# One 512-column exponent product for both sequences, with ten rows a row group

## The chip, the cores and the metric

The kernel runs on one core of one Trainium2 chip. The metric is device time in microseconds (us) of one execution, smaller is better. TensorE multiplies matrices and is written PE in the profile (PEld is its loading of the stationary operand); ScalarE is ACT, VectorE is DVE, GpSimd is POOL, and SyncE is SP, which here does nothing but issue DMA transfers.

## The reference

The input is `x` of four sequences with 256 tokens of 512 channels each. A layer norm feeds two branches, and the result is `x + s * g`:

- `s` is a Mamba2 block. An input projection gives a gate, a convolved and SiLU-activated `x`, `B` and `C`, and one `dt` for each of 128 heads. The scan runs in two chunks of 128 tokens a sequence. With `dA = dt * A` and `cs = cumsum(dA)` along a chunk, a head's decay matrix is `Lmat[l, s] = exp(cs[l] - cs[s])` for `s <= l`, and zero above. `Ydiag = (C B^T * Lmat) (x dt)`; the state that the first chunk hands to the second gives a further block, whose exponents are of the same form. Then gate, group RMS norm and output projection.
- `g` is the SiLU of a mixture of 16 experts, two of them chosen a token.

What the change touches is the making of the exponents `cs[l] - cs[s]`: for a pair of heads and a pair of sequences, three blocks of them (within the first chunk, from the first chunk to the second, within the second chunk), each 128 x 128 for each head and sequence.

## The kernel before, in words

Every engine has its own instruction list, written out by hand with semaphores; nothing is reordered by a planner. After a prologue (layer norm, router, experts, `dt` and the cumulated sums) the scan runs over eight head groups (`g`), two halves each (`half`, two of the four sequences), and eight steps a half (`s`), in each of which one pair of heads is at work. The eight groups run in a hardware loop with the first and last turns written out. All large products are split into a high and a low part of fp32r operands, so one product of 128 x 128 by 128 x 512 is three instructions (`product`, L454 to L457).

A *unit* below is one call of `exponents` (L593 to L607) for one pair of heads and one half: 8 x 2 x 8 = 128 units. A step on PE is: a gate block of the projection, another projection block, the transposes of `x` (`x_turn`, L614), the scan's own products (`scan`, L625 and L629), then the exponents of the pair two steps ahead (L604), then another projection block or a share of the output projection. So exponents stand between the scan and a projection, at the end of a step where `s` is 5.

The exponents come out of PE as a product whose contraction is very short. For block `blk` the rows lie on partitions from `32 * blk` on. `rowt` holds in its first two rows the high and low part of `cs` along the columns, for two heads (h) of two sequences (b); its further rows are constants, -1 where the row belongs to that head and zero elsewhere. `colt` holds ones in its first two rows and in the further rows the high and low part of `cs` along the stationary side. Six rows do for two heads of one sequence: 2 + 2 parts x 2 heads. A sequence has its own stationary operand (`colt[n % 2][rows, b, :]`), so there are two times three products of 256 columns. The three blocks lie on three different row groups of PE and go to three different PSUM banks (`seg[:, blk, :]`).

ScalarE (`decays`, L849 to L858) turns each unit's `seg` into exponentials as soon as `segs` is raised, VectorE multiplies them with the masked `C B^T` (L1257), and the scan uses them two steps later.

`rowt` and `colt` are double buffered by `n % 2`. Their changing rows come by DMA from `cs_scr`, a scratch in HBM that the prologue fills (L343 to L348). SP's list in a step is: the weights' pieces (`load_piece`, L376, each waiting for a slot of a ring of four), then the six small loads of the pair three steps ahead (`load_exponents`, L378 to L390), which wait until the exponents of two pairs earlier are done. The constant rows come from the constants by L327 (to `selrow`) and VectorE's copies at L1085 and L1204; `rowt` is used by the router's expert weights before that (`sel_f`).

Of the kernel before, what the change touches and what calls it, by code (L numbers as in the profile page):

```python
# [9 lines left out]
F32 = mybir.dt.float32  # L10
F32R = mybir.dt.float32r
U32 = mybir.dt.uint32

P = 128
# [3 lines left out]
NH, HD = 128, 64  # L18
# [5 lines left out]
NE, FI = 16, 56  # L24
NF = NE * FI // P
# [105 lines left out]
    return counted(*before)[n]  # L131

C_ID, C_TRI, C_NGT, C_A, C_IOTA, C_SEL, CW = 0, 128, 512, 640, 768, 784, 1296
ROWS = 6
CS = 3


def constants():
    c = np.zeros((P, CW), np.float32)
    i = np.arange(P)  # L140
    le = (i[:, None] <= i[None, :]).astype(np.float32)
    c[:, C_ID:C_ID + P] = np.eye(P)
    c[:, C_TRI:C_TRI + 3 * P] = np.concatenate([le, np.ones((P, P)), le], 1)
    c[:, C_NGT:C_NGT + P] = -(i[:, None] > i[None, :]).astype(np.float32)
    c[:, C_A:C_A + NH] = -(np.arange(NH) + 1)
    c[:, C_IOTA:C_IOTA + NE] = np.arange(NE)

    sel = np.zeros((P, 2, 256), np.float32)
    for part in range(2):
        for h in range(2):  # L150
            for blk in range(3):
                sel[32 * blk + 2 + 2 * part + h, h, :] = -1.0
    c[:, C_SEL:] = sel.reshape(P, 512)
    return c

# [5 lines left out]
def build(nc, hid, wstream, wdt, cparams, dtb, rw, consts, sel, out):  # L161
    with ExitStack() as ctx:
        def sb(name, shape, dt=F32):
            return ctx.enter_context(nc.sbuf_tensor(name, shape, dt))

        def psum(name, shape):
            return ctx.enter_context(nc.psum_tensor(name, shape, F32))

        def sem(name):
            return ctx.enter_context(nc.semaphore(name))  # L170

        cs_scr = nc.dram_tensor("cs_scr", [3, 2, NH, 4, P], F32).ap()
        dt_scr = nc.dram_tensor("dt_scr", [P, G, P], F32).ap()
        gate_scr = nc.dram_tensor("gate_scr", [T, H], F32).ap()

# [13 lines left out]
        part = sb("part", [P, 4, H])  # L191
        bc = sb("bc", [P, 2, H])
        gm = sb("gm", [P, 2, 2, 3 * P])
        conv = sb("conv", [P, 2, H])
        selrow = sb("selrow", [2 * 32 + ROWS, H])
        thx = sb("thx", [P, 2, H])
        thg = sb("thg", [P, 2, H])
        sq = sb("sq", [P, H])
        sqsum = sb("sqsum", [P, H])
        rowt = [sb(f"rowt{i}", [2 * 32 + ROWS, 2, 2 * P], F32R) for i in range(2)]  # L200
        colt = [sb(f"colt{i}", [2 * 32 + ROWS, 2, P], F32R) for i in range(2)]
        rwh = sb("rwh", [P, KT, NE], F32R)
        rwl = sb("rwl", [P, KT, NE], F32R)
        cst = sb("cst", [P, C_NGT])
# [13 lines left out]
        seg = psum("seg", [P, 3, H])  # L218
# [11 lines left out]
        S = {n: sem("s_" + n) for n in names}  # L230
# [4 lines left out]
        s_rc = [sem(f"s_rc{i}") for i in range(2)]  # L235

        def f32(ap):
            return ap.bitcast(F32)
# [35 lines left out]
        def has_pair(g, half, n):  # L274
# [9 lines left out]
        cs_lo_t = pflat[:, 0:12 * P].rearrange("p (t l) -> p t l", t=12)  # L284
        xflat = xdt[:, :, :, :].rearrange("p r t c -> p (r t c)")
        cs_hi_t = [t.rearrange("p (t l) -> p t l", t=4) for t in (xflat[:, 0:512], xflat[:, 512:1024],
                                                                  scratch[:, 4096:4608])]
# [4 lines left out]
        dt_raw = conv[:, 0:2, :]  # L292
        selraw = thg[0:NE, :, :].rearrange("p a b -> p (a b)")[:, 0:NE * FI]
        logit_rows = xc[0:NE, 6:8, :]
        sel_f = [rowt[f // 4][0:NE].rearrange("k h x -> k (h x)")[:, (f % 4) * P:(f % 4 + 1) * P] for f in range(NF)]
        wT_hi = [yT_hi[0:NE, 7, :], yT_lo[0:NE, 7, :]]
        wT_lo = [wo_hi[0:NE, 7, :], wo_lo[0:NE, 7, :]]
        rt = gm[:, 1].rearrange("p a b -> p (a b)")
# [13 lines left out]
        def _(sp):  # L312
# [27 lines left out]

            sp.wait_ge(S["cs_hi"], 3)
            sp.wait_ge(S["cs_lo"], 3)
            for r in range(2):  # L343
                for i in range(2):
                    nc.sync.dma_start(cs_scr[r, 0, :, 2 * i:2 * i + 2], cs_hi_t[i][:, r:4:2, :]).then_inc(S["scr"], 16)
                nc.sync.dma_start(cs_scr[r, 1], cs_lo_t[:, r:8:2, :]).then_inc(S["scr"], 16)
            nc.sync.dma_start(cs_scr[2, 0], cs_hi_t[2]).then_inc(S["scr"], 16)
            nc.sync.dma_start(cs_scr[2, 1], cs_lo_t[:, 8:12, :]).then_inc(S["scr"], 16)  # L348
            sp.wait_ge(S["dtv"], CS + 1)
            nc.sync.dma_start(dt_scr, drg).then_inc(S["dt_scr"], 16)  # L350
            for s in range(10, SEQ0):
                load_first(s)
                stores = [("w", 1, 10), ("w", 1, 12), ("x", 0, 0), ("x", 0, 2)]
                if FSEQ[s] in stores:
                    i = stores.index(FSEQ[s])
                    sp.wait_ge(S["fg"], i + 1)
                    nc.sync.dma_start(gate_scr[i * P:(i + 1) * P, :], part[:, i, :]).then_inc(s_gout[i], 16)
            sp.wait_ge(S["scr"], 8 * 16)
            sp.wait_ge(S["dt_scr"], 16)

            def load_piece(g, half, s, i):
# [16 lines left out]
            def load_exponents(g, half, n):  # L378
                if isinstance(g, int) and g == half == 0 and n < 2:
                    sp.wait_ge(S["ones"], 2)  # L380
                    sp.wait_ge(S["rows"], 2)
                sp.wait_ge(S["segs"], at(g, half, NJ, n - 1))
                heads = slice(g * GH + 2 * n, g * GH + 2 * n + 2) if isinstance(g, int) else bass.ds(g * GH + 2 * n, 2)
                seqs = slice(2 * half, 2 * half + 2)
                for blk in range(3):
                    p0 = 32 * blk
                    nc.sync.dma_start(f32(rowt[n % 2][p0:p0 + 2].rearrange("k h x -> k (h x)")),
                                      cs_scr[min(blk, 1), :, heads, seqs, :]).then_inc(s_rc[n % 2], 16)
                    nc.sync.dma_start(f32(colt[n % 2][p0 + 2:p0 + ROWS].rearrange("k b l -> k (b l)")),
                                      cs_scr[(0, 2, 1)[blk], :, heads, seqs, :]).then_inc(s_rc[n % 2], 16)  # L390

            def load_dt(g, half):
                sp.wait_ge(S["xdt"], at(g, half, NJ, -NJ))
# [56 lines left out]
        def _(pe):  # L450
# [17 lines left out]
            for i in range(NTT):  # L468
# [3 lines left out]
                for k in range(KT):  # L472
                    mm = nc.tensor.transpose(tbank[i % 3][:, k * P:(k + 1) * P], acc[:, i, k * P:(k + 1) * P], ident)
# [3 lines left out]
            for i in range(2):  # L477
                pe.wait_ge(S["xT_lo"], 4 * (i + 1))
                tok = slice(i * H, (i + 1) * H)
                for k in range(KT):  # L480
                    mm = product(pj[i][:, :], wo_hi[:, 7, k * P:(k + 1) * P], wo_lo[:, 7, k * P:(k + 1) * P],
                                 xT_hi[:, k, tok], xT_lo[:, k, tok], k == 0, k == KT - 1)
                mm.then_inc(S["pdt"], 1)
            pe.wait_ge(S["rwl"], 1)
            for i in range(2):
                tok = slice(i * H, (i + 1) * H)
                for k in range(KT):
                    mm = product(seg[0:NE, i, :], rwh[:, k, :], rwl[:, k, :], xT_hi[:, k, tok], xT_lo[:, k, tok],
                                 k == 0, k == KT - 1)
                mm.then_inc(S["rt_q"], 1)  # L490
            for i in range(2):
                pe.wait_ge(S["dt_raw"], i + 1)
                for t in range(4):
                    mm = nc.tensor.transpose((sc, ob)[i][:, t * P:(t + 1) * P], dt_raw[:, i, t * P:(t + 1) * P], ident)
                mm.then_inc(S["dt_T"], 1)
            pe.wait_ge(S["rt_c"], 2)
            for i in range(NTT):
                mm = nc.tensor.transpose(tb[:, i * NE:(i + 1) * NE],
                                         logit_rows[:, i // 4, (i % 4) * P:(i % 4 + 1) * P], ident[0:NE, 0:NE])
# [93 lines left out]
            def exponents(g, half, n):  # L593

                if n == NJ - 1 and not is_last(g, half):
                    pe.wait_ge(S["gm"], at(g, half, 2, 4))
                if n == 0:
                    pe.wait_ge(S["gm"], at(g, half, 2, 2))
                pe.wait_ge(S["exp"], at(g, half, NJ, n))
                pe.wait_ge(s_rc[n % 2], g * (8 * 96) + 96 * (4 * half + n // 2 + 1))  # L600
                for b in range(2):
                    for blk in range(3):
                        rows = slice(32 * blk, 32 * blk + ROWS)
                        mm = nc.tensor.matmul(  # L604
                            seg[:, blk, b * 2 * P:(b + 1) * 2 * P].rearrange("p (h l) -> p h l", h=2),
                            colt[n % 2][rows, b, :], rowt[n % 2][rows, :, b * P:(b + 1) * P], start=True, stop=True)
                mm.then_inc(S["segs"], 1)  # L607

            def x_turn(g, half, j):
# [429 lines left out]
        def _(dve):  # L1039
# [39 lines left out]
            dve.wait_ge(S["tail"], 16 * 6)  # L1079
            for i in range(2):  # L1080
                wide = slice(0, 512) if i == 0 else slice(512, NE * FI)
                nc.vector.tensor_copy(rowt[i][0:NE].rearrange("k h x -> k (h x)")[:, 0:wide.stop - wide.start],
                                      selraw[:, wide]).then_inc(S["selr"], 1)
            for i in range(2):
                nc.vector.tensor_scalar(colt[i][:, :, :].rearrange("k b l -> k (b l)"), cst[0:2 * 32 + ROWS, 0:2 * P],  # L1085
                                        0.0, 1.0, ALU.mult, ALU.add).then_inc(S["ones"], 1)
            dve.wait_ge(S["cpar"], 16)
            nc.vector.tensor_scalar(par[:, 0:C_DV], cpar[:, 0:C_DV], 0.5, None, ALU.mult).then_inc(S["cps"], 1)
# [73 lines left out]
            def gate_out(i):  # L1162
                dve.wait_ge(S["fot"], i + 1)
                if i == 0:
                    dve.wait_ge(S["scr"], 8 * 16)
                    dve.wait_ge(S["cs_p"], 3)
                if i >= 4:
                    dve.wait_ge(s_gout[i % 4], 16)
                nc.vector.scalar_tensor_tensor(out=part[:, i % 4, :], in0=thg[:, i % 2, :], scalar=1.0,
                                               in1=(sc, ob)[i % 2][:, :], op0=ALU.add, op1=ALU.mult  # L1170
                                               ).then_inc(S["fg"], 1)
# [29 lines left out]
                expert_lo(e)  # L1201
            dve.wait_ge(S["fw"], 2 * NF)
            for i in range(2):
                nc.vector.tensor_copy(rowt[i][:, :, :].rearrange("k h x -> k (h x)"), selrow[:, :]  # L1204
                                      ).then_inc(S["rows"], 1)


# [239 lines left out]
```

## Time and profile before

| | us |
|---|---|
| median of three runs | 1733.6 (1731.6 to 1734.77) |
| the profiled execution, its own time | 1733.94 |
| its span, first to last instruction | 1731.8 |
| PE busy | 1670.0, 9236 products |
| DVE busy | 1492.6 |
| ACT busy | 1028.1 |
| POOL busy | 924.9 |
| exponents, PE busy on L604 | 64.8, 768 products |
| mean granted clock of PE | 0.991 of 2.4 GHz |

A busy time is the union of an engine's instructions. Products are pipelined: one instruction's time covers its whole way through the engine, so a product of 512 columns that is shown with 0.39 us is followed by the next one 0.23 us after its start. What a product costs is read from the distance between starts.

### The profile page before, as it was taken

How to read it: one execution, taken by the hardware profiler on the slowest of the kernel's cores; microseconds unless marked ns; L12 is line 12 of the kernel's file. 1: busy time of each engine (PE TensorE's matmuls, PEld its weight loads, DVE VectorE, ACT ScalarE, POOL GpSimd, SP SyncE). 2: the span in 40 equal slices, each digit the busy share in tenths (PEclk: the TensorE clock that was granted, in tenths of full speed). 3: DMA queues.
4: the chain of work that ended last, by engine and by line, in shares of the span. 5: the costliest groups of instructions: out<-in, count | busy, mean ns of one | idle time of the engine just before them, and what ended most of it. 6: DMA issues, size and time to landing. Idle time of an engine off the chain costs nothing.

```text
span 1731.8 us, 31320 instructions
## 1 busy us (share of the span) xinstructions
PE 1670.0 (96%) x9236; PEld 1307.0 (75%) x9236; DVE 1492.6 (86%) x1729; ACT 1028.1 (59%) x1601; POOL 924.9 (53%) x593
## 2 busy tenths in 40 slices
PE   7699989999999999999999999999999999999996
PEld 5477867777777777777777777777777777777775
DVE  6533698898999899998999899989999899989996
ACT  4233476666666667666666666566666666665751
POOL 3442265555565555565565556555655555555652
PEclk9799999999999999999999999999999999999999
DMA  3332222212221122122222222222221222122204
GB/s 120 111 96 69 76 76 71 65 52 66 76 66 52 64 78 71 58 58 64 79 64 57 59 72 69 60 59 71 77 59 46 76 72 62 61 60 74 70 21 146
DMA packets 73458, 121.39 MB, mean 70 GB/s; under 512 B 12366, under 2 KB 17870, under 8 KB 73252
## 3 DMA queue, kind: packets, MB, share of 16 engines
q1 hardware_dynamic: 72676, 117.92, 22.7%
q8 instruction: 89, 1.46, 0.4%
q14 instruction: 117, 0.96, 0.2%
q10 hardware_dynamic: 576, 1.05, 0.2%
HBM read 112.64 MB, written 6.29 MB: 69 GB/s over the span
## 4 chain that ended last, share of the span: by engine, by line
PE 73%; DVE 15%; issue 7%; ACT 2%; POOL 1%; DMA 1%; DVEq 0%; SPq 0%; ACTq 0%; POOLq 0%
PE pj L455 13%; PE pj L457 12%; PE pj L456 12%; PE sc L625 6%; PE ob L455 6%; PE ob L456 5%; PE ob L457 5%; DVE conv L1229 3%; PE seg L604 3%; PE tb L614 3%; PE sc L629 3%; DVE wo_lo L1293 2%; DVE decay L1257 2%; DVE xc L1243 1%; DVE yT_lo L1285 1%
## 5 line engine op out<-in xcount | busy, mean ns | idle before, releaser
L966 POOL TENSOR_TENSOR w_lo<-stg,w_hi 128x512 fp32r<-128x512 f32 x316 | 514.3, 1628 | 430.4 <-ACT w_hi L832 335.8
L455 PE MATMUL pj<-xT_hi,w_hi 128*128 128x512 f32 x1208 | 480.8, 398 | 7.6 <-DVE conv L1229 5.1
L456 PE MATMUL pj<-xT_lo,w_hi 128*128 128x512 f32 x1208 | 472.1, 391 | 0.0
L457 PE MATMUL pj<-xT_hi,w_lo 128*128 128x512 f32 x1208 | 472.1, 391 | 0.0
L1229 DVE SCALAR_TENSOR_TENSOR conv<-pj,par,conv 128x510 f32<-128x510 f32 (+2 forms) x480 | 357.2, 744 | 60.1 <-ACT conv L840 47.8
L996 POOL TENSOR_TENSOR xc<-xc,thg 128x512 f32<-128x512 f32 x128 | 202.5, 1582 | 259.8 <-DVE xc L1280 259.8
L1257 DVE TENSOR_TENSOR decay<-decay,gm 128x1536 f32<-128x1536 f32 x128 | 282.7, 2209 | 0.0
L455 PEld LDWEIGHTS pj<-xT_hi,w_hi 128*128 128x128 f32 x1208 | 227.3, 188 | 66.6 <-DVE conv L1229 8.1
L457 PEld LDWEIGHTS pj<-xT_hi,w_lo 128*128 128x128 f32 x1208 | 227.3, 188 | 49.1
L456 PEld LDWEIGHTS pj<-xT_lo,w_hi 128*128 128x128 f32 x1208 | 227.5, 188 | 45.1
L455 PE MATMUL ob<-wo_hi,yT_hi 128*128 128x512 f32 x540 | 223.3, 414 | 7.4 <-DVE part L1306 4.9
L1002 POOL TENSOR_TENSOR sqsum<-sqsum,sq 128x512 f32<-128x512 f32 x112 | 174.2, 1555 | 78.4 <-ACT sq L876 78.4
L456 PE MATMUL ob<-wo_lo,yT_hi 128*128 128x512 f32 x540 | 212.8, 394 | 0.0
L457 PE MATMUL ob<-wo_hi,yT_lo 128*128 128x512 f32 x540 | 210.7, 390 | 0.0
L855 ACT ACTIVATE decay<-seg 128x1024 f32<-128x1024 f32 x128 | 131.6, 1028 | 130.5 <-PE seg L604 130.3
L1243 DVE SCALAR_TENSOR_TENSOR xc<-thx,conv 128x512 f32<-128x512 f32 x128 | 182.3, 1424 | 15.0 <-ACT thx L847 14.9
L840 ACT ACTIVATE conv<-pj,par 128x512 f32<-128x512 f32 x160 | 124.2, 776 | 111.0 <-PE pj L457 110.9
L832 ACT ACTIVATE w_hi<-stg 128x512 fp32r<-128x512 f32 x285 | 176.6, 620 | 20.2 <-PE pj L457 15.7
L847 ACT ACTIVATE thx<-conv 128x512 f32<-128x512 f32 x160 | 99.8, 624 | 135.5 <-DVE conv L1229 135.2
L863 ACT ACTIVATE thg<-pj 128x512 f32<-128x512 f32 x128 | 76.0, 594 | 143.4 <-PE pj L457 143.4
L625 PE MATMUL sc<-decay,xdt 128*64 128x256 f32 x1024 | 160.5, 392 | 0.0
L858 ACT ACTIVATE decay<-decay 128x1024 f32<-128x1024 f32 x128 | 136.2, 1064 | 4.1
(169 smaller groups left out, 2270.6 us busy)
## 6 DMA issues: line engine op xcount, KB each, us to landing
stg<-wstream SPq DMA_DIRECT2D x387, 256.0 KB, 2.7
rowt<-cs_scr SPq DMA_DIRECT2D x384, 4.0 KB
colt<-cs_scr SPq DMA_DIRECT2D x384, 4.0 KB
acc<-hid SPq DMA_DIRECT2D x8, 256.0 KB, 4.7
decay<-gate_scr SPq DMA_DIRECT2D x8, 256.0 KB, 4.1
xc<-hid SPq DMA_DIRECT2D x8, 256.0 KB, 5.4
out<-acc SPq DMA_DIRECT2D x8, 256.0 KB, 2.0
gate_scr<-part SPq DMA_DIRECT2D x4, 256.0 KB, 2.0
```

Source lines behind the costliest of these rows:

```text
L455: nc.tensor.matmul(dst, hi_w, hi_x, start=first, stop=False)
L456: nc.tensor.matmul(dst, hi_w, lo_x, start=False, stop=False)
L457: return nc.tensor.matmul(dst, lo_w, hi_x, start=False, stop=last)
L625: nc.tensor.matmul(sc[hd, c0:c0 + 2 * P], xdt[:, j % 2, 2 * b, hd], decay[:, j % NDEC, 2 * b + h, 0:2 * P], start=True, stop=False)
L832: nc.scalar.activation(w_dest(slot(*p[1:]), 0), stg[:, c % RING, :], ACT.Copy).then_inc(S["wh"], 1)
L858: nc.scalar.activation(d[:, 0:3:2], d[:, 0:3:2], ACT.Exp, scale=-1.0).then_inc(S["exp"], 1)
L966: nc.gpsimd.tensor_tensor(w_dest(n, 1), stg[:, s % RING, :], f32(w_dest(n, 0)), ALU.subtract).then_inc(S["wl"], 1)
L996: nc.gpsimd.tensor_tensor(xc[:, j, :], xc[:, j, :], thg[:, j % 2, :], ALU.mult).then_inc(S["yg"], 1)
L1002: nc.gpsimd.tensor_tensor(sqsum[:, :], sqsum[:, :], sq[:, :], ALU.add).then_inc(S["sa"], 1)
L1229: nc.vector.scalar_tensor_tensor(out=y[:, :, n:], in0=x[:, :, 0:256 - n], scalar=par[:, 5 * m + 3 - n:5 * m + 4 - n], in1=y[:, :, n:], op0 ...
L1243: nc.vector.scalar_tensor_tensor(out=dst, in0=thx[:, m % 2, :], scalar=1.0, in1=conv[:, m % 2, :], op0=ALU.add, op1=ALU.mult).then_inc(S[" ...
L1257: nc.vector.tensor_tensor(d, d, gm[:, half].unsqueeze(2).to_broadcast([P, 2, 2, 3 * P]), ALU.mult).then_inc(S["w"], 1)
```

## The change

Both sequences' columns go into one product. `ROWS` is ten: two rows of ones against `cs` along the columns, and 2 parts x 2 heads x 2 sequences of `cs` along the stationary side, each with its own constant row in `rowt`. A unit is three products of 512 columns, with one stationary operand of 10 x 128 for each block in place of two of 6 x 128. `colt` loses its sequence axis. The scratch `cs_scr` gets a layout in which a half's two heads and two sequences lie in one run, which is written in 12 transfers in place of 8; a unit still has six loads, three of `rowt` (two rows) and three of `colt` (now eight rows of 512 B in place of four rows of 1 KB). The order of work, the buffers and the semaphores stay; only the two waits on `scr` count 12 in place of 8.

```diff
-ROWS = 6
+ROWS = 10
...
-    sel = np.zeros((P, 2, 256), np.float32)
+    sel = np.zeros((P, 2, 2, P), np.float32)
...
-            for blk in range(3):
-                sel[32 * blk + 2 + 2 * part + h, h, :] = -1.0
+            for b in range(2):
+                for blk in range(3):
+                    sel[32 * blk + 2 + 4 * part + 2 * h + b, h, b, :] = -1.0
...
-        cs_scr = nc.dram_tensor("cs_scr", [3, 2, NH, 4, P], F32).ap()
+        cs_scr = nc.dram_tensor("cs_scr", [3, 2, 2, NH, 2, P], F32).ap()
...
-        rowt = [sb(f"rowt{i}", [2 * 32 + ROWS, 2, 2 * P], F32R) for i in range(2)]
-        colt = [sb(f"colt{i}", [2 * 32 + ROWS, 2, P], F32R) for i in range(2)]
+        rowt = [sb(f"rowt{i}", [2 * 32 + ROWS, 2, 2, P], F32R) for i in range(2)]
+        colt = [sb(f"colt{i}", [2 * 32 + ROWS, P], F32R) for i in range(2)]
...
-            for r in range(2):
-                for i in range(2):
-                    nc.sync.dma_start(cs_scr[r, 0, :, 2 * i:2 * i + 2], cs_hi_t[i][:, r:4:2, :]).then_inc(S["scr"], 16)
-                nc.sync.dma_start(cs_scr[r, 1], cs_lo_t[:, r:8:2, :]).then_inc(S["scr"], 16)
-            nc.sync.dma_start(cs_scr[2, 0], cs_hi_t[2]).then_inc(S["scr"], 16)
-            nc.sync.dma_start(cs_scr[2, 1], cs_lo_t[:, 8:12, :]).then_inc(S["scr"], 16)
+            for i in range(2):
+                for r in range(2):
+                    nc.sync.dma_start(cs_scr[r, 0, i], cs_hi_t[i][:, r:4:2, :]).then_inc(S["scr"], 16)
+                    nc.sync.dma_start(cs_scr[r, 1, i], cs_lo_t[:, 4 * i + r:4 * i + 4:2, :]).then_inc(S["scr"], 16)
+                nc.sync.dma_start(cs_scr[2, 0, i], cs_hi_t[2][:, 2 * i:2 * i + 2, :]).then_inc(S["scr"], 16)
+                nc.sync.dma_start(cs_scr[2, 1, i], cs_lo_t[:, 8 + 2 * i:10 + 2 * i, :]).then_inc(S["scr"], 16)
...
-                    nc.sync.dma_start(f32(rowt[n % 2][p0:p0 + 2].rearrange("k h x -> k (h x)")),
-                                      cs_scr[min(blk, 1), :, heads, seqs, :]).then_inc(s_rc[n % 2], 16)
-                    nc.sync.dma_start(f32(colt[n % 2][p0 + 2:p0 + ROWS].rearrange("k b l -> k (b l)")),
-                                      cs_scr[(0, 2, 1)[blk], :, heads, seqs, :]).then_inc(s_rc[n % 2], 16)
+                    nc.sync.dma_start(f32(rowt[n % 2][p0:p0 + 2].rearrange("k h b l -> k (h b l)")),
+                                      cs_scr[min(blk, 1), :, half, heads]).then_inc(s_rc[n % 2], 16)
+                    nc.sync.dma_start(f32(colt[n % 2][p0 + 2:p0 + ROWS]),
+                                      cs_scr[(0, 2, 1)[blk], :, half, heads].rearrange("p h b l -> p (h b) l")).then_inc(s_rc[n % 2], 16)
...
-                for b in range(2):
-                    for blk in range(3):
-                        rows = slice(32 * blk, 32 * blk + ROWS)
-                        mm = nc.tensor.matmul(
-                            seg[:, blk, b * 2 * P:(b + 1) * 2 * P].rearrange("p (h l) -> p h l", h=2),
-                            colt[n % 2][rows, b, :], rowt[n % 2][rows, :, b * P:(b + 1) * P], start=True, stop=True)
+                for blk in range(3):
+                    rows = slice(32 * blk, 32 * blk + ROWS)
+                    mm = nc.tensor.matmul(seg[:, blk, :].rearrange("p (b h l) -> p b h l", b=2, h=2), colt[n % 2][rows, :],
+                                          rowt[n % 2][rows].rearrange("k h b l -> k b h l"), start=True, stop=True)
...
-                nc.vector.tensor_scalar(colt[i][:, :, :].rearrange("k b l -> k (b l)"), cst[0:2 * 32 + ROWS, 0:2 * P],
+                nc.vector.tensor_scalar(colt[i][:, :], cst[0:2 * 32 + ROWS, 0:P],
```

## Rows read from the trace of the kernel before

**Rows 1.** The page's first part: busy time, share of span, instructions.

```profile
span 1731.8 us, 31320 instructions
PE 1670.0 (96%) x9236; PEld 1307.0 (75%) x9236; DVE 1492.6 (86%) x1729; ACT 1028.1 (59%) x1601; POOL 924.9 (53%) x593
```

**Rows 2.** Busy time by stretch, the loop's one: each engine's, count, clock.

```profile
200.00:1680.00 1480.00, 1463.15 (x8330) 1150.99 (x8329) 1356.73 (x1490) 947.92 (x1468) 843.31 (x528) 1.00 0.22 65
```

**Rows 3.** Waits: who waited for whom, total us, times, longest.

```profile
PE pj L455 <- POOL w_lo L966: 1.5, 4, 0.5
```

**Rows 4.** Chain of waits, one unit: start, us, what.

```profile
907.81 0.44 PE seg L604 x6
```

**Rows 5.** L604's instructions: duration ns min/median/max, first and last start, shapes.

```profile
L604 PEld LDWEIGHTS seg<-rowt,colt x768: 181/183/185, 192.1 to 1686.5; 6*128 6x128 f32 x192
L604 PE MATMUL seg<-rowt,colt x768: 271/326/384, 192.1 to 1686.6; 6*128 6x256 f32 x192
```

**Rows 6.** Timeline of PE around that unit: start, us to the last end.

```profile
907.42 0.39 PE L629 MATMUL sc<-decay,xdt 128*64 128x128 f32 x4
907.74 0.51 PE L604 MATMUL seg<-rowt,colt 6*128 6x256 f32 x6
908.18 0.50 PE L455 MATMUL ob<-wo_hi,yT_hi 128*128 128x512 f32 x1
908.52 0.40 PE L456 MATMUL ob<-wo_lo,yT_hi 128*128 128x512 f32 x1
908.76 0.40 PE L457 MATMUL ob<-wo_hi,yT_lo 128*128 128x512 f32 x1
```

**Rows 7.** Timeline of PEld, the weight loads of the same stretch.

```profile
907.74 0.30 PEld L604 LDWEIGHTS seg<-rowt,colt 6*128 6x128 f32 x6 [0.17 <-issue]
908.18 0.19 PEld L455 LDWEIGHTS ob<-wo_hi,yT_hi 128*128 128x128 f32 x1
908.29 0.19 PEld L456 LDWEIGHTS ob<-wo_lo,yT_hi 128*128 128x128 f32 x1
```

**Rows 8.** L604 alone in stretches of 10 ns: PE, PEld under way (count).

```profile
907.84:907.85 0.01, 0.01 (x3) 0.01 (x4) 1.00 0.00 0
907.85:907.86 0.01, 0.01 (x3) 0.01 (x6) 1.00 0.00 0
907.95:907.96 0.01, 0.01 (x3) 0.01 (x3) 1.00 0.00 0
907.97:907.98 0.01, 0.01 (x6) 0.01 (x3) 1.00 0.00 0
```

**Rows 9.** SP's issues of the exponents' loads: duration ns min/median/max.

```profile
L387 SPq DMA_DIRECT2D rowt<-cs_scr x384: 240/272/430, 174.9 to 1669.4; - x192
L389 SPq DMA_DIRECT2D colt<-cs_scr x384: 623/651/794, 175.2 to 1669.9; - x192
```

**Rows 10.** The waits of SP's own queue.

```profile
SPq L376 <- POOL w_lo L966: 296.4, 121, 6.0
SPq L387 <- PE seg L604: 295.5, 64, 9.6
```

**Rows 11.** Line L376, the weights' loads: time to landing.

```profile
DMA to landing us min/median/max: 2.3/2.6/4.6
```

**Rows 12.** Timeline of SP and of ACT, one weights' load and its reader.

```profile
873.45 0.97 SPq L376 DMA_DIRECT2D stg<-wstream  x2
...
878.80 0.71 ACT L828 ACTIVATE wo_hi<-stg,par 128x512 fp32r<-128x512 f32 x1
```

**Rows 13.** Timeline of SP and ACT in the prologue, the scratch's stores.

```profile
62.09 0.69 SPq L346 DMA_DIRECT2D cs_scr<-part  x1
...
66.39 0.65 SPq L336 DMA_DIRECT2D stg<-wstream  x1
...
74.66 0.63 ACT L747 ACTIVATE w_hi<-stg 128x512 fp32r<-128x512 f32 x1
```

**Rows 14.** Timeline of DVE in the prologue.

```profile
23.78 0.48 DVE L1085 TENSOR_SCALAR colt<-cst 70x256 fp32r<-70x256 f32 x2
...
33.53 0.69 DVE L1092 TENSOR_TENSOR decay<-sc,part 128x512 f32<-128x512 f32 x1 [6.82 <-PE sc L494]
```

More of the change, by code:

```diff
@@ L294, in build @@
         logit_rows = xc[0:NE, 6:8, :]
-        sel_f = [rowt[f // 4][0:NE].rearrange("k h x -> k (h x)")[:, (f % 4) * P:(f % 4 + 1) * P] for f in range(NF)]
+        sel_f = [rowt[f // 4][0:NE].rearrange("k h b l -> k (h b l)")[:, (f % 4) * P:(f % 4 + 1) * P] for f in range(NF)]
         wT_hi = [yT_hi[0:NE, 7, :], yT_lo[0:NE, 7, :]]
@@ L357, in _ @@
                     nc.sync.dma_start(gate_scr[i * P:(i + 1) * P, :], part[:, i, :]).then_inc(s_gout[i], 16)
-            sp.wait_ge(S["scr"], 8 * 16)
+            sp.wait_ge(S["scr"], 12 * 16)
             sp.wait_ge(S["dt_scr"], 16)
@@ L383, in load_exponents @@
                 heads = slice(g * GH + 2 * n, g * GH + 2 * n + 2) if isinstance(g, int) else bass.ds(g * GH + 2 * n, 2)
-                seqs = slice(2 * half, 2 * half + 2)
                 for blk in range(3):
                     p0 = 32 * blk
-                    nc.sync.dma_start(f32(rowt[n % 2][p0:p0 + 2].rearrange("k h x -> k (h x)")),
-                                      cs_scr[min(blk, 1), :, heads, seqs, :]).then_inc(s_rc[n % 2], 16)
-                    nc.sync.dma_start(f32(colt[n % 2][p0 + 2:p0 + ROWS].rearrange("k b l -> k (b l)")),
-                                      cs_scr[(0, 2, 1)[blk], :, heads, seqs, :]).then_inc(s_rc[n % 2], 16)
+                    nc.sync.dma_start(f32(rowt[n % 2][p0:p0 + 2].rearrange("k h b l -> k (h b l)")),
+                                      cs_scr[min(blk, 1), :, half, heads]).then_inc(s_rc[n % 2], 16)
+                    nc.sync.dma_start(f32(colt[n % 2][p0 + 2:p0 + ROWS]),
+                                      cs_scr[(0, 2, 1)[blk], :, half, heads].rearrange("p h b l -> p (h b) l")).then_inc(s_rc[n % 2], 16)
             def load_dt(g, half):
@@ L1081, in _ @@
                 wide = slice(0, 512) if i == 0 else slice(512, NE * FI)
-                nc.vector.tensor_copy(rowt[i][0:NE].rearrange("k h x -> k (h x)")[:, 0:wide.stop - wide.start],
+                nc.vector.tensor_copy(rowt[i][0:NE].rearrange("k h b l -> k (h b l)")[:, 0:wide.stop - wide.start],
                                       selraw[:, wide]).then_inc(S["selr"], 1)
             for i in range(2):
-                nc.vector.tensor_scalar(colt[i][:, :, :].rearrange("k b l -> k (b l)"), cst[0:2 * 32 + ROWS, 0:2 * P],
+                nc.vector.tensor_scalar(colt[i][:, :], cst[0:2 * 32 + ROWS, 0:P],
                                         0.0, 1.0, ALU.mult, ALU.add).then_inc(S["ones"], 1)
@@ L1164, in gate_out @@
                 if i == 0:
-                    dve.wait_ge(S["scr"], 8 * 16)
+                    dve.wait_ge(S["scr"], 12 * 16)
                     dve.wait_ge(S["cs_p"], 3)
@@ L1203, in _ @@
             for i in range(2):
-                nc.vector.tensor_copy(rowt[i][:, :, :].rearrange("k h x -> k (h x)"), selrow[:, :]
+                nc.vector.tensor_copy(rowt[i][:, :, :, :].rearrange("k h b l -> k (h b l)"), selrow[:, :]
                                       ).then_inc(S["rows"], 1)
```

## The prediction

> **What bounds the kernel now.** I read the page's busy shares first, then the busy time by stretch, then the waits, and last the timeline of one unit. The reader is to see in the first that PE is busy 96% of the span [rows 1]. The second sharpens this: from 200 to 1680 us, where all but a few of the 128 units lie, PE is busy 1463.15 of 1480 us at a granted clock of 1.00, and DVE, the next engine, 1356.73 [rows 2]. PE hardly waits there for what SP and POOL deliver: projections waited 1.5 us in all for a weight's low part [rows 3]. So in this stretch the time is the sum of the distances between PE's instructions, and what a unit gains or loses on PE is gained or lost nearly one for one. The chain of waits agrees: the unit at 907.81 stands on it whole, with 0.44 us [rows 4]. There are 768 / 6 = 128 units [rows 5], so the exponents are 128 x 0.44 = 56 us of the span, 3%. That is all that this change can work on in the loop; 0.2% of the time is 3.5 us, or 27 ns a unit.
>
> **The unit on PE.** The busy number of L604 (64.8 us) and the count of six products invite the thought that half of them gone is half of the time gone. The timeline says otherwise. Six products with 271 to 384 ns each [rows 5] fit into 0.51 us [rows 6], so they run side by side: in the stretch at 907.84 three are under way, and from 907.97 six [rows 8]. They come as two waves of three, one product on each of the three row groups. The waves' costs:
>
> - First wave, with nothing ahead of it to hide its weight loads: loads from 907.74, the second wave's loads from 907.85 [rows 7, 8]. So a load holds the path for 0.11 us. The same shows behind the unit, where the first load of the output projection starts at 908.18 and the next at 908.29 [rows 7].
> - The second wave's loads, from 907.85 to about 907.96, lie beside the first wave's streaming, which runs from 907.85 until the second wave starts at about 907.97 [rows 8]. They cost the path nothing. That is 0.12 us for 256 columns, beside 0.23 to 0.24 us for 512 columns in the projections (908.52 to 908.76, [rows 6]), so streaming goes by the column.
> - The second wave, from 907.97 to the next load at 908.18 [rows 6, 7], is 0.21 us, of which 0.115 us is its streaming (half of 0.23) and 0.095 us a tail.
> - The tail is not the second wave's own. The four last scan products, of 128 columns, end at 907.81 [rows 6]; PE's weight loading had been idle for 0.17 us when the unit began at 907.74 [rows 7], although no data was awaited ("issue"). I read both as one thing: PE lets the work in flight run on before it goes from one division of the array to another, here into groups of 32 rows and back. The change keeps both turns.
>
> Sum before: 0.11 + 0.115 + 0.115 + 0.095 = 0.435 us, against 0.44 read off. After: one wave of three with 512 columns each: 0.11 + 0.23 + 0.095 = 0.435 us. A second way: the first product behind the unit is also one of 512 columns with its load exposed, and takes 908.18 to 908.52 = 0.34 us until the next starts [rows 6]; 0.34 + 0.095 = 0.435 us. So what is removed, three weight loads and three product instructions a unit, lay beside streaming, and what is streamed is the same 512 columns a row group. I take 5 ns a unit off (0.44 read against 0.435), which is 128 x 0.005 = 0.6 us. Ten rows in place of six stay in the same row group of 32; the projection's products stream 128 rows at 0.23 us for 512 columns, so the count of rows is no term. ACT, which waits for `segs`, gets its signal after the last product's full way: 907.74 + 0.50 (that of the 512-column product with its load exposed, [rows 6]) = 908.24, against 907.74 + 0.51 = 908.25 before. It starts when it did.
>
> Bounds for a unit: the rows have steps of 10 ns, and the sum has two of them that don't cancel, so 0.42 to 0.455 us, or -2.6 to +1.9 us in all. Wider, from the nearest rows: at best the tail belongs to the second wave alone and goes (-0.095 us, -12 us in all); at worst three products of 512 columns don't run side by side and take 3 x 0.23 in place of 0.23 (+0.46 us, +59 us). I take the row nearest to each, that is the waves as seen.
>
> **A rule weighed.** The Trainium skill, "TensorEngine Tiling (Array Packing)", section "Instruction Overhead", puts about 60 cycles of overhead on each matmul. By it a wave less would save some 25 ns a unit at 2.4 GHz, 3.2 us in all, and three products less in sequence 75 ns, 9.6 us (estimates from that page). The rows leave less room: products of 512 columns follow each other at 0.23 to 0.24 us [rows 6], and two waves of 256 took 0.12 and 0.115.
>
> **SP's queue in the loop.** A unit has six loads as before, behind the same wait for `segs`, and behind them in SP's list are the weights' loads of the next step. `rowt` goes from four runs of 1 KB to two of 2 KB, `colt` from four of 1 KB to eight of 512 B. The issue of a `rowt` load took 0.27 us and of a `colt` load 0.65 us [rows 9]. The trace has no load of eight rows, so I bound a `colt` issue by 0.27 (the `rowt` one) and 1.30 us (twice its own), that is -1.1 to +2.0 us of SP a unit, and take 0.65, the nearest. The cover is SP's waiting: 296.4 us for free slots and 295.5 us for the exponents themselves [rows 10]. At a tight place a weights' load issued at 873.45 lands 2.6 us later, at 876.05, and its reader starts at 878.80 [rows 11, 12]: 2.7 us to spare, more than the 2.0. The `rowt` and `colt` rows themselves are needed two units after their issue, and units come every (1686.6 - 192.1) / 127 = 11.8 us [rows 5]; 512 B pieces can't eat that. Cost: nothing.
>
> **Prologue.** Four more stores of the scratch at 0.69 us at most [rows 13] put 2.8 us ahead of the weights' load that is issued at 66.39. It would land at 66.39 + 2.8 + 4.6 (the slowest landing, [rows 11]) = 73.8, and its reader starts at 74.66 [rows 13]. Cost: nothing, with 0.9 us to spare at the worst; at the bound of half that cover gone, under 1 us once. VectorE writes ones into 128 columns in place of 256, 0.48 us before at 23.78 and less after, and then stands idle 6.82 us ahead of 33.53 [rows 14]: no gain.
>
> **The sum.** In the profiled execution's own time, 1733.94 (span 1731.8 and 2.1 around it): 1733.9 - 0.6 = 1733.3. The median of the runs is 0.3 lower, so I say 1733.0.
>
> **The rivals.**
> - *The wave that goes had a price of its own (faster).* If a share of the 0.095 us tail, or a fixed cost a product as in the rule above, went with the second wave, the gain is 0.03 to 0.095 us a unit, 3.8 to 12 us, so 1721 to 1730. For it: the tail has a row only as a difference. Against it: the idle 0.17 us ahead of the unit, at a turn of the same kind with other products ahead of it [rows 7]. Chance 0.19.
> - *SP's issue becomes the bound (slower).* If eight rows make a `colt` issue not 0.65 but 1.95 us, SP is 3 x 1.3 = 3.9 us later a unit, and the weights' loads behind are 1.2 us beyond the 2.7 us to spare. It decides from (2.7 / 3 =) 0.9 us more an issue. Taken once in each of the 16 halves, and passed to PE whole, 16 x 1.2 = 19 us at the most; a third of it 6 us, since POOL's low parts run ahead of PE, so about 1739. For it: `colt` is already more than twice the price of `rowt` with the same bytes. Against it: the bound above of 1.30. Chance 0.08.
> - *Wide products don't run side by side (slower).* +59 us if none do, 1792; from 27 ns a unit it can be measured. Against it: the waves of 256 columns did, to different banks. Chance 0.03.
>
> **How the numbers follow.** The forecast, no change that can be measured, has 0.70, with its own range of 1730.5 to 1736. A measurement of this kernel can't tell less than about 0.2% from no change, 3.5 us. Taking in some of the faster case, down to 1728, and the nearer part of the slower, up to 1737, leaves about 0.2 outside. Faster by over 0.2% has 0.19, within it 0.70, slower 0.11.
>
> **What would show it.** Right: L604 has 384 products of 10 x 512, three to a unit, all starting within 10 ns; from the unit's first weight load to the next line's load there are still 0.43 to 0.44 us; PE's busy time of the loop stretch moves by under 3 us. ACT's wait for L604 stays. Wrong: that distance comes to 0.41 or less (the wave had a price), or to 0.46 or more (row groups hinder each other); or SP's `colt` issue is over 1.5 us and PE waits for L966.

## The result: 0.35% faster, with a unit that is no shorter

The changed kernel took 1727.3 us (median; 1725.3 to 1729.3) against 1733.6: a ratio of 0.9965, 95% interval 0.9955 to 0.9975, so 4.3 to 7.8 us gained. The forecast was 1733.0 with 0.70 on no change; the result lies 0.7 us under the range of 1728 to 1737.

The page of the changed kernel, first part, beside [rows 1]:

```profile
span 1724.1 us, 30556 instructions
PE 1663.7 (96%) x8852; PEld 1291.8 (75%) x8852; DVE 1492.8 (87%) x1729; ACT 1025.9 (60%) x1601; POOL 926.3 (54%) x593
```

384 products and as many loads have gone, and PE is as full as it was. The exponents' instructions, beside [rows 5] (duration ns min/median/max, first and last start):

```profile
L603 PE MATMUL seg<-rowt,colt x384: 485/497/502, 190.3 to 1680.2; 10*128 10x512 f32 x192
```

From the first unit to the last the loop took 1489.9 us against 1494.3 before: 4.4 us gained there. The rest of this execution's gain lies ahead of the first unit and behind the last one. There, kernels with the very same prologue and end differ as much (first unit at 189.4 to 193.2 us, 43.8 to 46.3 us from the last unit on, over all the runs below), so the loop is what can be read closely.

The same stretch of PE's timeline as in [rows 6], after:

```profile
903.73 0.50 PE L603 MATMUL seg<-rowt,colt 10*128 10x512 f32 x3
904.17 0.50 PE L455 MATMUL ob<-wo_hi,yT_hi 128*128 128x512 f32 x1
904.50 0.39 PE L456 MATMUL ob<-wo_lo,yT_hi 128*128 128x512 f32 x1
904.73 0.39 PE L457 MATMUL ob<-wo_hi,yT_lo 128*128 128x512 f32 x1
904.96 0.40 PE L455 MATMUL ob<-wo_hi,yT_hi 128*128 128x512 f32 x1
...
907.02 0.39 PE L455 MATMUL pj<-xT_hi,w_hi 128*128 128x512 f32 x1
```

and how that of before went on behind [rows 6]:

```profile
909.00 0.40 PE L455 MATMUL ob<-wo_hi,yT_hi 128*128 128x512 f32 x1
909.23 0.40 PE L456 MATMUL ob<-wo_lo,yT_hi 128*128 128x512 f32 x1
...
911.07 0.39 PE L455 MATMUL pj<-xT_hi,w_hi 128*128 128x512 f32 x1
```

Three products stand in 0.50 us, and from their start to the next line's there are 0.44 us, as before. The gain is in what follows: twelve full-size products took 908.18 to 911.07 = 2.89 us before and 904.17 to 907.02 = 2.85 us after. Distances of 0.24 us stood in [rows 6] already (908.52, 908.76, and on to 909.00); in the steady flow it is 0.2267 us, three to 0.68.

Worked out from the starts in the trace over all units from 200 us on, 111 in the middle of a step (all but one with the scan ahead) and 16 without it (`s` is 5, behind a share of the output projection): a unit lasts 437 ns before and 435 after, and the first distance behind it is 341 and 333 ns (medians of all). The next ten distances exceed ten steady ones by 54 ns on average before and 27 after (without the scan ahead 51 and 8). I call the last number the **excess**.

All distances from the first unit to the last, added up, show where the 4.4 us lie. From one full-size product to the next PE took 1104.86 us before and 1100.33 after, 4.5 us less. Within the units and from them to the next product it took 0.2 us less, and everywhere else together 0.3 us more.

### The profile page after: what moved, and what is told of

Its sections match the earlier page's. It is cut to its first block, busy times and chain, and to the rows that moved or that the text cites. A ratio compares the mean times of both kernels' runs of the same rounds, so it can differ in the third digit from the quotient of the medians.

```text
span 1724.1 us, 30556 instructions
## 1 busy us (share of the span) xinstructions
PE 1663.7 (96%) x8852; PEld 1291.8 (75%) x8852; DVE 1492.8 (87%) x1729; ACT 1025.9 (60%) x1601; POOL 926.3 (54%) x593
## 4 chain that ended last, share of the span: by engine, by line
PE 74%; DVE 15%; issue 7%; ACT 2%; POOL 1%; DVEq 0%; DMA 0%; ACTq 0%; SPq 0%; POOLq 0%
PE pj L455 13%; PE pj L457 12%; PE pj L456 12%; PE sc L623 6%; PE ob L455 6%; PE ob L457 5%; PE ob L456 5%; DVE conv L1227 4%; PE seg L603 3%; PE tb L612 3%; PE sc L627 3%; DVE wo_lo L1291 2%; DVE decay L1255 2%; DVE xc L1241 1%; DVE yT_lo L1283 1%
```

## The experiments

All start from the changed kernel, but for the one called otherwise. Unit and first distance behind it are medians over the 127 units from 200 us on, in ns. Excess in ns, mean over the units, scan ahead / no scan ahead; expectations that name it from an earlier run differ from the table by some 3 ns for the 16 units without the scan ahead, some of which follow a wait of PE. Loop from the first unit's start to the last one's in the profiled execution, us; ratio to the kernel before by the runs.

| kernel | products a unit | unit, ns | first, ns | excess | loop | ratio (95%) |
|---|---|---|---|---|---|---|
| before | 6 | 437 | 341 | 54 / 51 | 1494.3 | 1 |
| changed | 3 | 435 | 333 | 27 / 8 | 1489.9 | 0.9965 (0.9955 to 0.9975) |
| x1, halves | 6 | 436 | 341 | 53 / 53 | 1494.0 | 1.0006 (0.9997 to 1.0015) |
| x2, resend | 3 + 3 | 460 | 334 | 16 / 48 | 1492.1 | 0.9997 (0.9988 to 1.0006) |
| x4, resend twice | 3 + 6 | 563 | 337 | 18 / 31 | 1502.6 | 1.0036 (1.0022 to 1.0050) |
| x3, waits | 3 | 435 | 333 | 25 / 13 | 1491.1 | 0.9976 (0.9966 to 0.9985) |
| x6, one block | 1 | 420 | 337 | 27 / 24 | 1490.1 | 0.9963 (0.9949 to 0.9977) |
| x7, one block, halves | 2 | 428 | 335 | 38 / 39 | 1491.3 | 0.9978 (0.9969 to 0.9987) |
| x8, nine | 9 | 488 | 335 | 39 / 34 | 1495.8 | 1.0009 (1.0000 to 1.0018) |
| x9, three turned | 3 | 434 | 338 | 22 / 11 | 1489.3 | 0.9971 (0.9960 to 0.9982) |
| x10, six turned | 6 | 434 | 337 | 22 / 4 | 1488.9 | 0.9978 (0.9969 to 0.9987) |
| x11, second wave turned | 6 | 437 | 341 | 54 / 50 | 1493.3 | 0.9998 (0.9989 to 1.0007) |
| x15, first wave turned | 6 | 434 | 337 | 22 / 5 | 1490.2 | 0.9986 (0.9977 to 0.9995) |
| x16, **before**, turned | 6 | 434 | 337 | 23 / 9 | 1489.6 | 0.9974 (0.9963 to 0.9986) |
| x13, order 1, 0, 2 | 3 | 435 | 335 | 23 / 23 | 1490.9 | 0.9969 (0.9956 to 0.9981) |
| x14, order 0, 2, 1 | 3 | 430 | 339 | 32 / 17 | 1491.5 | 0.9976 (0.9966 to 0.9985) |

**x1: is it the products, or the new rows and loads?**

```diff
-                for blk in range(3):
-                    ... matmul(seg[:, blk, :] ..., colt[n % 2][rows, :], rowt[n % 2][rows] ...)
+                for b in range(2):
+                    for blk in range(3):
+                        ... matmul(seg[:, blk, b * 2 * P:(b + 1) * 2 * P] ..., colt[n % 2][rows, :], rowt[n % 2][rows, :, b, :] ...)
```

> The changed kernel's data, loads, scratch and prologue, but each block's product of 512 columns is issued as two of 256 (six products a unit in two waves, as before). Theory A (what was gained lies behind the unit: short products put the full-size products that follow onto a slower pace, and three short products less shorten that stretch): the unit itself stays at 0.43 to 0.44 us, the eleven products behind it go back from an excess of about 27 ns to about 54 ns over their steady distance, the first of them from 0.333 to 0.341 us; 35 to 40 ns a unit, so about 4.5 to 5 us longer than the changed kernel: ratio to the kernel before 0.998 to 1.000. Theory B (the gain comes from the new layout, its stores or loads): the time stays at about 1727, ratio 0.9965, and the distances behind the unit stay short.

Ratio 1.0006 and an excess of 53 / 53: theory A's numbers. The new rows, loads, scratch and prologue bring nothing; the gain hangs on how the products are issued.

**x2 and x4: more short products**, which compute the first 64 columns again.

```diff
+                for blk in range(3):
+                    ... matmul(seg[:, blk, 0:64], colt[n % 2][rows, :], rowt[n % 2][rows, 0, 0, 0:64] ...)
```

> The changed kernel with three short products more a unit: behind the three of 512 columns each block computes its first 64 columns once more, to the same place with the same values. Six products a unit as in the kernel before, but no second wave of 256 columns. The extra wave's loads lie beside the wide streaming, so the unit itself grows by about 64 columns, 0.035 us (4.5 us in all). Theory A (number of short products): the excess behind the unit goes back to about 54 ns as well, so 4.5 + 4.5 = 9 us longer than the changed kernel, ratio about 1.0015. Theory C (the waves of 256 columns as such slow what follows): the excess stays at 27 ns, only 4.5 us longer, ratio about 0.999.

> As the one before, with the 64 columns computed again in two sets of 32: nine products a unit, the same columns streamed. Theory A: the excess behind the unit is at or over that with six products (54 ns) unless it has a ceiling, since a unit of six without the scan ahead showed no less than one with it; the unit grows by a wave more, some 0.06 to 0.11 us over the three-product unit. Theory C: excess 27 ns.

Neither theory. With six products the excess fell to 16 ns with the scan ahead and rose to 48 without, with nine it was 18 and 31. More short products do not mean a longer stretch, and theory A in this form fell.

**x3: the sequencer.** Six waits on semaphores raised long before, behind the unit.

> The changed kernel with six waits more in PE's list behind each unit, on semaphores that have long been raised, so nothing is awaited and the array has no more work. Theory A1 (the slow stretch is PE's sequencer catching up: it delivers the following products late): the slow stretch gets longer, excess 40 ns or more against 27, the time 2 us or more over the changed kernel's. Theory A2 (the slow stretch comes from the array or its queue after short products, whatever the sequencer has to do): distances unchanged, time within 1 us of the changed kernel.

The excess stayed (25 / 13), which speaks against A1. The loop took 1.2 us more, a little over what A2 allows, and 1.0 us of it lies between the units and the next product. At five of the 16 units without the scan ahead that product came 0.1 to 0.3 us later; ahead of these five PE had been waiting, their start 878 to 995 ns behind that of the product ahead. So the waits cost something there, and next to nothing where PE was in the flow.

**x5 and x12: a short product in the middle of the flow.** In 288 projection blocks the eighth of twelve products is cut in two.

```diff
+                        for c in range(2):
+                            ... matmul(dst[:, c * 256:(c + 1) * 256], hi_w, xT_lo[:, k, t0:t0 + 256], start=False, stop=False)
```

> The changed kernel with one product more in each of 288 projection blocks of the scan, far from any unit: the eighth of a block's twelve products (512 columns) is issued as two of 256. Theory D (every product costs a fixed price beside its columns; in the steady flow the distance of 0.2267 us less 512 columns at 2.4 GHz, 0.2133 us, makes it 13 ns, and three products of that price are 40 ns, about the 38 ns a unit that the change brought): the pair takes 0.240 us in place of 0.227, 288 x 0.0133 = 3.8 us, ratio to the kernel before about 0.9987. Theory E (the slow stretch has nothing to do with a price a product; it follows the turn of the array between divisions): the pair takes 0.227 us, time as the changed kernel, ratio 0.9965. If the products behind the pair slow down as they do behind a unit, more than 3.8 us.

```profile
912.44 0.39 PE L465 MATMUL pj<-xT_hi,w_hi 128*128 128x512 f32 x1
912.66 0.40 PE L468 MATMUL pj<-xT_lo,w_hi 128*128 128x256 f32 x2
912.90 0.40 PE L469 MATMUL pj<-xT_hi,w_lo 128*128 128x512 f32 x1
913.13 0.40 PE L455 MATMUL pj<-xT_hi,w_hi 128*128 128x512 f32 x1
913.37 0.39 PE L456 MATMUL pj<-xT_lo,w_hi 128*128 128x512 f32 x1
913.60 0.40 PE L457 MATMUL pj<-xT_hi,w_lo 128*128 128x512 f32 x1
```

The pair took 232 ns (113 and 119), 5 over a steady distance, and behind it came 233, 236, 228 and 232 (medians): 22 ns over the steady pace in those four, some 28 from the pair's start on. The loop took 7.9 us more than the changed kernel's, ratio 1.0029 (1.0018 to 1.0039). So the slow stretch needs no turn of the array and no unit, which is against theory E, and its cost is twice what D gives.

> As the kernel with a product of 512 columns split in two in 288 projection blocks, but into 384 and 128 in place of 256 and 256. With 256 and 256 the pair took 232 ns for 227 and the products behind were 26 ns late in all, 7.9 us in the loop. A load's 0.11 us fits beside 384 columns (0.16 us) but not beside 128 (0.053 us), so the pair takes about 0.16 + 0.11 = 0.27 to 0.28 us, 45 to 50 ns over 227, 13 to 14 us. Theory N (one short product more is one product's price, 26 ns behind it): excess behind 26 ns, 20 us in all over the changed kernel, ratio about 1.008. Theory F: excess behind anywhere from 0 to 60 ns, not 26; 13 to 31 us.

The loop took 13.7 us more, ratio 1.0066 (1.0052 to 1.0080): below N's 20. But the distances between the projections' products alone grew by 21.2 us; the other steps, 3.5 us of it at the step from a block to the transposes, took 7.5 us less. So x12 does not decide between N and F. The place was not as expected either. The pair took 231 ns (171 and 60), and the next product came only 280 ns later. That its load had no cover beside 128 columns is the likely reason; no run tests it alone.

**x6, x7, x8: one, two and nine products.** x6 and x7 leave out two of the three blocks, so they serve to time the flow only.

> The changed kernel with a single product a unit: the block from the first chunk to the second; the blocks within the chunks are left out. The turn to 32-row groups, the one exposed load and the streaming of 512 columns stay, so the unit keeps 0.43 us. Theory D: two products less, 27 ns a unit, 3.4 us under the changed kernel, ratio 0.9945, excess behind the unit lower than 27 ns. Theory W (what counts is the number of waves, not of products): as the changed kernel, ratio 0.9965, excess behind a unit 27 ns with the scan ahead, 6 ns without.

> As the one before (one block alone, two left out), but its 512 columns in two products of 256: two waves of one product. Theory D: one product less than the changed kernel, 13 ns a unit, 1.7 us under it, ratio 0.9955. Theory W: two waves as in the kernel before, so its excess behind the unit, 54 ns with and without the scan ahead, and its first distance of 0.341 us: ratio 0.999 to 1.000.

> The changed kernel's data with nine products a unit, in waves of 256, 128 and 128 columns: the columns stay 512. The unit: the third wave's loads (0.11 us) don't fit beside a wave of 128 columns, so about 0.485 us in place of 0.435, +6 us. Theory D: six products more than the changed kernel cost 80 ns a unit in all, unit and stretch behind together, +10 us, ratio about 1.002. Theory W: excess behind the unit at least that of two waves (54 ns), first distance 0.341: 0.05 + 0.035 us a unit, +10.8 us, ratio 1.003; it tells itself from D by where: D allows any excess, W wants 54 ns or more.

For x6, W's excess of 27 came, but 24 without the scan, not 6, and D's 3.4 us did not come (loop 1490.1 against 1489.9); for x7, 38 / 39 is neither 54 nor under 27; x8's loop took 5.9 us more than the changed kernel's, no more than its longer unit (53 ns x 127 = 6.7 us), under D and W both, and its excess (39 / 34) is under W's 54. Neither number of products nor of waves orders the excess: with the scan ahead it was 27 with one product, 38 with two, 27 with three, 16 and 53 with six (x2, x1), 18 and 39 with nine (x4, x8).

**x9, x10, x11: the same products in another order of blocks.**

```diff
-                for blk in range(3):
+                for blk in (2, 1, 0):
```

> The changed kernel with its three products a unit issued in the order of blocks 2, 1, 0 in place of 0, 1, 2: the same number, columns, loads and waves. Theory N (the stretch behind a unit is set by how many products, or waves, it has): excess 27 ns with the scan ahead and 6 ns without, as in the changed kernel, ratio to the kernel before 0.9965. Theory F (any break of the even flow of full-size products is followed by up to eleven distances in which the flow finds its pace again; where it enters depends on the fine order and timing of the break, not on the number): the excess may come out anywhere from 0 to 60 ns; a move by over 10 ns in either of the two cases speaks for F; 1.3 us go with each 10 ns.

> The changed kernel's data in six products of 256 columns as in the kernel before, but each wave in the order of blocks 2, 1, 0. Theory N: excess 54 ns, ratio 1.000. Theory F: the excess may leave 54 ns; if it falls to 30 ns or less, ratio 0.998 or less, the kernel before paid for how its six products stood and not for their number.

> Six products of 256 columns, the first wave in the order of blocks 0, 1, 2 and the second in 2, 1, 0, so that block 2's two products follow each other. A row group's second load may have to wait a few ns longer, so the unit may grow by up to 0.1 us (12 us) if the second wave waits as a whole. Theory N: excess 54 ns. Theory F: anywhere from 0 to 60 ns.

x10 decides: six products a unit, as many as before, in two waves as before, and the excess is 22 / 4 in place of 53 / 53 in x1, with the loop 5.1 us under x1's. With three products the order moves the excess by 5 and 3 ns, less than the 10 that were named (x9). With only the second wave turned all stays as it was (x11).

**x16: the kernel before, with that order and nothing else.**

```diff
-                    for blk in range(3):
+                    for blk in (2, 1, 0):
```

> The kernel before, unchanged but for one word: each wave of its six products is issued in the order of blocks 2, 1, 0 in place of 0, 1, 2. Six rows, two stationary operands, old scratch and loads. Theory F (the excess behind a unit comes from how the unit breaks the flow, and the change's gain was that alone): excess about 21 ns with the scan ahead and about 1 ns without, as with the six turned products on the new data; ratio to the kernel before 0.997 to 0.998, the changed kernel's gain without the change. Theory N+ (the ten rows or the new loads have a part in it): excess 54 ns, ratio 1.000.

```profile
905.29 0.50 PE L604 MATMUL seg<-rowt,colt 6*128 6x256 f32 x6
905.72 0.50 PE L455 MATMUL ob<-wo_hi,yT_hi 128*128 128x512 f32 x1
906.06 0.40 PE L456 MATMUL ob<-wo_lo,yT_hi 128*128 128x512 f32 x1
906.29 0.39 PE L457 MATMUL ob<-wo_hi,yT_lo 128*128 128x512 f32 x1
...
908.57 0.39 PE L455 MATMUL pj<-xT_hi,w_hi 128*128 128x512 f32 x1
```

PE's timeline of x16, as above: six products of 6 x 256, and the twelve products behind take 905.72 to 908.57 = 2.85 us, the changed kernel's number. Excess 23 / 9, loop 1489.6 against 1489.9, ratio 0.9974 (0.9963 to 0.9986), whose interval overlaps much of the changed kernel's. From one full-size product to the next PE took 4.4 us less than in the kernel before, as in the changed kernel (4.5). That is what theory F named: the gain needs neither ten rows nor fewer products.

**x15, x13, x14: which order.**

> Six products of 256 columns on the new data, the first wave in the order 2, 1, 0, the second in 0, 1, 2. With both waves in 0, 1, 2, or only the second turned, the excess was 53 to 56 ns; with both turned 21 and 1. If the first wave's order decides: 21 and 1 ns, ratio 0.998. If both must be turned: 54 ns, ratio 1.000.

> The changed kernel, its three products in the order of blocks 1, 0, 2. Orders 0, 1, 2 and 2, 1, 0 gave an excess of 27 and 21 ns with the scan ahead and 6 and 10 ns without, and the same time. Theory F: anywhere from 0 to 60 ns, up to 3 us below or 4 us above the changed kernel. If the order no longer matters with three products: 20 to 27 ns, ratio 0.9965 to 0.997.

> The changed kernel, its three products in the order of blocks 0, 2, 1. As the one before: theory F anywhere from 0 to 60 ns of excess; if the order does not matter with three products, 20 to 27 ns and ratio 0.9965 to 0.997. A version under 10 ns with the scan ahead would be 2 us faster than the changed kernel.

Turning the first wave alone does it (22 / 5). Its ratio, 0.9986 (0.9977 to 0.9995), is the weakest of those kernels whose first wave is turned, though 0.998 lies in its interval; its loop of 1490.2 is as short as the others'. With three products, orders 1, 0, 2 and 0, 2, 1 give 23 / 23 and 32 / 17. No order came under 20 ns with the scan ahead, and none of these kernels can be told from the changed one as better.

## Why the prediction was wrong

- **What bounds the kernel** held: the time of the loop is the sum of PE's distances, and tens of nanoseconds a unit showed in the runs.
- **The unit** held: 0.435 us was worked out and 0.435 measured; the second wave's loads were indeed no price of their own. ACT's signal comes when it did: `decays` starts 115 ns after the next line's first product in both kernels (114 before, medians).
- **The step that failed** is the border of the sum: "from the unit's first weight load to the next line's load". I ended a unit's price there and took the products behind it at their steady distance. They were not: the ten distances after the first exceeded it by 54 ns a unit before and by 27 after, a term that the sum put at nothing, and the 0.24 us in [rows 6] said so. I used that very row as "0.23 to 0.24 us" for the price of columns. The second way took the product behind the unit, 0.34 us, for a fixed price of a full-size product with its load exposed; it depends on what stands ahead of it, and took 341 ns before and 333 after.
- **The rivals.** "The wave that goes had a price of its own" gave 1721 to 1730 and had 0.19; the time fell into it by luck, as its mechanism did not hold: x16 has both waves and all six products and the same gain, and x6, with a single product, gains no more. So the 60 cycles a matmul of the Trainium skill ("TensorEngine Tiling (Array Packing)", section "Instruction Overhead"), from which 25 to 75 ns a unit came, are not what was saved here. SP's issue of eight rows took 0.652 us at the median against 0.651 in [rows 9], so the value taken in that bound held. Wide products did run side by side.
- **The prologue** held. The scratch's stores took 4.7 us before (61.12 to 65.80) and 7.6 after (62.01 to 69.57), 2.9 us more where 2.8 was said. The first weights' load went out at 70.07 in place of 66.39, 3.7 us later, since the first store also began 0.9 us later in this execution; the load's reader started at 74.44, and at 74.66 before. The first store before:

```profile
61.12 0.93 SPq L345 DMA_DIRECT2D cs_scr<-xdt  x2
```

and after, SP and the load's reader:

```profile
62.01 0.68 SPq L346 DMA_DIRECT2D cs_scr<-xdt  x1
...
69.57 0.45 SPq L351 DMA_DIRECT2D dt_scr<-decay  x1
70.07 2.29 SPq L337 DMA_DIRECT2D stg<-wstream  x4
...
74.44 0.63 ACT L745 ACTIVATE w_hi<-stg 128x512 fp32r<-128x512 f32 x1
```

- **What was to show it right** was too narrow: the distance of 0.43 to 0.44 us came out, PE's busy time in the loop stretch hardly moved (1462.97 us against 1463.15), and the time still did. A fixed stretch that PE fills in both kernels cannot show that its work ends sooner, and a test on the changed step alone could not see what its neighbour paid.

## What to carry to other kernels

When one engine is full, read the price of a group of instructions from the last steady instruction ahead of it to the first steady one behind it, not from its own first to its own last. Before dividing work into fewer instructions, try the same instructions in another order: here one changed order brought what the whole change brought. And when an edit wins, change the old code in the smallest way that could bring the same before naming the cause.

## What the runs showed of the hardware

A break of PE's even flow of full-size products is paid for again behind it. The distances then run through one fixed series, 240, 235, 233, 236, 224, 231, 236, 228, 232, 231 ns, and stay at 226.7 from there; what differs is where it is entered. All 2032 units of the table's kernels from 200 us on follow it to within 2 ns: from some place on, in part with one to three other distances ahead, or not at all, at the steady pace from the start. The kernel before mostly entered it at the top (341, then 240; 102 of 127 units), the changed one mostly near the sixth place (333, then 231), and without the scan ahead mostly not at all (11 of 16). The kernel before with its order turned (x16) entered it at the seventh place in 94 of 111 units with the scan ahead. The whole series costs 59 ns. No short product is needed: in the kernel before, PE stood idle for 2.72 us near the end and went through it from the top.

```profile
1717.50 0.50 PE L455 MATMUL ob<-wo_hi,yT_hi 128*128 128x512 f32 x1 [2.72 <-DVE part L1306]
1717.85 0.40 PE L456 MATMUL ob<-wo_lo,yT_hi 128*128 128x512 f32 x1
1718.09 0.40 PE L457 MATMUL ob<-wo_hi,yT_lo 128*128 128x512 f32 x1
1718.32 0.40 PE L455 MATMUL ob<-wo_hi,yT_hi 128*128 128x512 f32 x1
```

The steady distance itself is 226.7 ns for 512 columns of fp32r at a granted clock of 1.00. The Trainium skill ("TensorE: Matmul & The Clock Gate", section "Back-to-back issue gap") puts an isolated product at N / 2.4 + 2.5, which is 216 ns, and one of 512 columns in a stream of loads and products at about 131 ns. The trace does not agree with the second, and has 11 ns more than the first in the steady flow and 17 more on average over the ten places of the series (2326 ns in all). Here the measurement decides.

What stays open is what in PE the series is, and why the order of the first wave's row groups decides where it is entered. The runs speak against each of these as its sole cause: the sequencer's waits (x3), the turn of the array (x5), the number of products (x6, x8, x10), and ScalarE's reads of `seg`, which start at much the same 117 and 115 ns (medians) behind units without the scan ahead in the kernel before (excess 51 ns) and in the changed one (8 ns). No run varied the traffic of the other engines or of DMA; that the series had the same lengths wherever it came makes it an unlikely cause.
